# Attention scores and row maxima from float32r operands of 52 rows a head, two heads in 64-row tiles

### What is the reference?

```python
q = (x @ Wq).reshape(B, T, nh, hd).transpose(0, 2, 1, 3)      # nh = hd = 16; k and v alike
attn = jnp.einsum('bhqd,bhkd->bhqk', q, k) / jnp.sqrt(jnp.float32(hd))
attn = attn + bias[None, :, None, :]                          # slopes[:, None] * (arange(T) - 511)
masked = jnp.where(causal[None, None], attn, jnp.finfo(jnp.float32).min)
probs = jax.nn.softmax(masked, axis=-1)
out = jnp.einsum('bhqk,bhkd->bhqd', probs, v).transpose(0, 2, 1, 3).reshape(B, T, C) @ Wo
...
x = x + _layernorm(attention(_layernorm(x)))
x = x + _layernorm(experts(_layernorm(x)))                    # c = top-2 softmax weights
# h = silu(x @ W1[e]) * (x @ W3[e]); y = h @ W2[e]
```

### What was edited?

Q and K are split into two float32 parts, rounded for float32r, in place of three bfloat16 parts. Three products of 16 rows, two rows for the maximum and two for the bias make 52 rows a head. One head of a pair lies in rows 0 to 51 and the other in rows 64 to 115 of the same operand, so that a product reads only one 64-row half of the array; the halves alternate from head to head. The 128x128 masks are added as two 64-row products instead of one of 128 rows. The maxima are turned by eight float32r products instead of four in bfloat16, and written to Q by two instructions instead of four. In the projection the split takes one VectorE operation instead of three. V is stored at 17 columns a head, not 32.

```diff
-Q_PARTS = (1, 1, 2, 0, 0, 0)
-K_PARTS = (0, 1, 0, 0, 1, 2)
-PROD = len(Q_PARTS) * HD
-MAXROW = PROD
-ROWS = PROD + 6
-PART_ROWS = 3 * HD
+HALF = P // 2
+HH, HP = 2, 2
+MAXROW = 2 * HD
+LAST_PART = MAXROW + 4
+ROWS = LAST_PART + HD
+VW = HD + 1
+V_PITCH = HPG * VW + 32 - VW
...
-    k_rows = np.ones((G, 6, HPG, T), bf16)
-    for n, part in enumerate((high, mid, low)):
-        k_rows[:, 3 + n] = part.reshape(G, HPG, T)
-    q_rows = np.zeros((6, HPG, CH), bf16)
...
+    high = twelve_bits(bias)
+    k_rows = np.ones((G, HH, 4, HP, T), f32)
+    for n, part in enumerate((high, bias - high)):
+        k_rows[:, :, 2 + n] = part.reshape(G, HP, HH, T).transpose(0, 2, 1, 3)
+    q_rows = np.zeros((4, HP, CH), f32)
+    q_rows[2:] = 1
     future = np.triu(np.ones((P, P), f32), 1) * f32(-1e30)
-    masks = np.stack([np.eye(P, dtype=f32), future, future.T]).astype(bf16)
+    halves = [m.reshape(2, HALF, P).transpose(1, 0, 2) for m in (np.eye(P, dtype=f32), future, future.T)]
+    masks = np.stack([np.concatenate([m, m]) for m in halves]).astype(bf16)
...
+            pool.dma_start(operands.q_rows.bitcast(F32R), q_rows).then_inc(rows_in, 16)
+            pool.dma_start(operands.k_rows.bitcast(F32R), k_rows).then_inc(rows_in, 16)
             pool.wait_ge(weights_in, 48)
             for w, raw in zip(w_sb, w_raw):
                 for k in range(KC):
-                    last = pool.tensor_copy(w[:, k, :].rearrange("p (g d h) -> p g h d", g=G, d=HD),
-                                            raw[:, k, :].rearrange("p (g h d) -> p g h d", g=G, d=HD))
+                    for a in range(HH):
+                        last = pool.tensor_copy(
+                            w[:, k, :].rearrange("p (g a d b) -> p a g b d", g=G, a=HH, d=HD)[:, a],
+                            raw[:, k, :].rearrange("p (g b a d) -> p a g b d", g=G, a=HH, d=HD)[:, a])
...
-                pool.memset(v_st[s][:, :, :, HD:HD + 1], 1.0)
-                last = pool.memset(v_st[s][:, :, :, HD + 1:32], 0.0)
+                last = pool.memset(v_st[s][:, :, :, HD:VW], 1.0)
...
                     pass_wait(sp, passed)
-                    store = (q_parts, k_parts)[t // 2]
-                    for gg in range(2):
-                        dst = store[2 * (t % 2) + gg, 0:PART_ROWS, :, bass.ds(n * CH, CH)].rearrange(
-                            "(part d) h t -> (d h) part t", d=HD)
-                        sp.dma_start(dst, parts[s][64 * gg:64 * gg + 64, t, :, :]).then_inc(qk_stored[s], 16)
+                    store = (q_parts, k_parts)[t // 2].rearrange("part g a d b t -> (g a d b) part t")
+                    sp.dma_start(store[(t % 2) * P:(t % 2 + 1) * P, :, bass.ds(n * CH, CH)],
+                                 parts[s][:, t, :, :]).then_inc(qk_stored[s], 16)
...
-                    base = n * SPLIT_STEPS + 2 * t
                     dve.wait_ge(high_ready, n * 4 + (t + 1))
                     nc.vector.scalar_tensor_tensor(
-                        out=rest[:], in0=qk_ps[:, t, :], scalar=SCALE if t < 2 else 1.0,
-                        in1=parts[s][:, t, 0, :], op0=ALU.mult, op1=ALU.subtract).then_inc(split_step, 1)
-                    dve.wait_ge(split_step, base + 1)
-                    nc.vector.tensor_copy(parts[s][:, t, 1, :], rest[:]).then_inc(split_step, 1)
-                    dve.wait_ge(split_step, base + 2)
-                    nc.vector.tensor_tensor(parts[s][:, t, 2, :], rest[:], parts[s][:, t, 1, :],
-                                            ALU.subtract).then_inc(split_done, 1)
-                    dve.wait_ge(split_done, n * 4 + (t + 1) + ONE)
+                        out=parts[s][:, t, 1, :].bitcast(F32R), in0=qk_ps[:, t, :], scalar=SCALE if t < 2 else 1.0,
+                        in1=parts[s][:, t, 0, :], op0=ALU.mult, op1=ALU.subtract).then_inc(split_done, 1)
...
-                    nc.scalar.activation(parts[s][:, t, 0, :], qk_ps[:, t, :], ACT.Copy,
+                    nc.scalar.activation(parts[s][:, t, 0, :].bitcast(F32R), qk_ps[:, t, :], ACT.Copy,
...
-        self.k_sb = kit.sb("a_k", [P, HPG, T], BF16)
-        self.q_sb = [kit.sb(f"a_q{s}", [P, HPG, CH], BF16) for s in range(EARLY)]
+        self.k_sb = kit.sb("a_k", [P, HP, T])
...
-        self.masks_sb = [kit.sb(f"a_mask{n}", [P, P], BF16) for n in range(3)]
+        self.masks_sb = [kit.sb(f"a_mask{n}", [P, 2, P], BF16) for n in range(3)]
         self.masks_in = kit.sem("a_masks_in")
+        self.ident = kit.sb("a_ident", [P, P])
+        self.ident_ready = kit.sem("a_ident_ready")
...
-        for part in range(3):
-            first, times = Q_PARTS.index(part), Q_PARTS.count(part)
-            src = self.q_parts[g, part * HD:(part + 1) * HD, :, tok]
-            eng.dma_start(dst[first * HD:(first + times) * HD, :, :],
-                          src.unsqueeze(0).broadcast_to([times, HD, HPG, CH])).then_inc(done, 16)
-        eng.dma_start(dst[PROD:ROWS, :, :], self.q_rows).then_inc(done, 16)
+        for a in range(HH):
+            r0 = a * HALF
+            eng.dma_start(dst[r0:r0 + MAXROW, :, :], self.q_parts[0, g, a, :, :, tok].unsqueeze(0).broadcast_to(
+                [2, HD, HP, CH])).then_inc(done, 16)
+            eng.dma_start(dst[r0 + MAXROW:r0 + LAST_PART, :, :], self.q_rows).then_inc(done, 16)
+            eng.dma_start(dst[r0 + LAST_PART:r0 + ROWS, :, :], self.q_parts[1, g, a, :, :, tok]).then_inc(done, 16)
     def load_k(self, eng, g, n):
         tok = slice(n * CH, (n + 1) * CH)
-        for r0, r1 in ((0, 2 * HD), (2 * HD, PART_ROWS), (PART_ROWS, PROD)):
-            eng.dma_start(self.k_sb[r0:r1, :, tok], self.k_parts[g, 0:r1 - r0, :, tok]).then_inc(self.k_in[n], 16)
-        eng.dma_start(self.k_sb[PROD:ROWS, :, tok], self.k_rows[g, :, :, tok]).then_inc(self.k_in[n], 16)
+        done = self.k_in[n]
+        for a in range(HH):
+            r0 = a * HALF
+            eng.dma_start(self.k_sb[r0:r0 + MAXROW, :, tok], self.k_parts[:, g, a, :, :, tok]).then_inc(done, 16)
+            eng.dma_start(self.k_sb[r0 + MAXROW:r0 + LAST_PART, :, tok], self.k_rows[g, a, :, :, tok]).then_inc(done, 16)
+            eng.dma_start(self.k_sb[r0 + LAST_PART:r0 + ROWS, :, tok], self.k_parts[0, g, a, :, :, tok]).then_inc(done, 16)
...
-        v_sb = kit.sb("a_v", [P, NT, HPG * 32])
+        v_sb = kit.sb("a_v", [P, NT, V_PITCH])
...
-        ident, mask_q, mask_k = operands.masks_sb
+        eye_halves, mask_q, mask_k = operands.masks_sb
+        ident = operands.ident
...
-        max_rest = kit.sb("a_max_rest", [P, TPC, HPG])
-        max_cols = kit.sb("a_max_cols", [P, TPC, HPG, 32], BF16)
+        max_cols = kit.sb("a_max_cols", [P, TPC, HP, P])
+        cols = [max_cols[:].rearrange("p j b (a e) -> p j b a e", a=HH)[:, :, :, :, MAXROW + part] for part in range(2)]
...
-            eng.dma_start(v_sb[:, n * TPC:(n + 1) * TPC, :],
+            eng.dma_start(v_sb[:, n * TPC:(n + 1) * TPC, 0:HPG * VW],
...
             pe.wait_ge(operands.masks_in, 48)
+            pe.wait_ge(operands.ident_ready, 1)
...
+            def add_mask(out, mask, a, half):
+                rows = slice(a * HALF, (a + 1) * HALF)
+                return nc.tensor.matmul(out, eye_halves[rows, half, :], mask[rows, half, :], start=False, stop=half == 1)
...
             def max_unit(slot, c, kc, j, hp):
                 diagonal = kc == c % NCH
                 width = (j + 1) * P if diagonal else CH
-                for hh in range(2):
-                    h = 2 * hp + hh
-                    last = nc.tensor.matmul(mx_ps[slot][:, hh, 0:width], q_sb[c % SLOTS_Q][0:ROWS, h, j * P:(j + 1) * P],
-                                            k_sb[0:ROWS, h, kc * CH:kc * CH + width], start=True, stop=not diagonal)
-                    if diagonal:
-                        last = nc.tensor.matmul(mx_ps[slot][:, hh, width - P:width], ident[:], mask_q[:],
-                                                start=False, stop=True)
+                for a in range(HH):
+                    rows = slice(a * HALF, a * HALF + ROWS)
+                    last = nc.tensor.matmul(mx_ps[slot][:, a, 0:width],
+                                            q_sb[c % SLOTS_Q][rows, hp, j * P:(j + 1) * P].bitcast(F32R),
+                                            k_sb[rows, hp, kc * CH:kc * CH + width].bitcast(F32R), start=True,
+                                            stop=not diagonal)
+                for half in range(2 if diagonal else 0):
+                    for a in range(HH):
+                        last = add_mask(mx_ps[slot][:, a, width - P:width], mask_q, a, half)
                 last.then_inc(max_ready, 1)
             def turn(slot):
-                for j in range(TPC):
-                    last = nc.tensor.matmul(mx_ps[slot][:, 0, j * P:(j + 1) * P],
-                                            max_cols[:, j, :, :].rearrange("p h e -> p (h e)"), ident[:],
-                                            start=True, stop=True)
+                for b in range(HP):
```

(116 more changed lines are left out.)

### What does the profiler show before the change?

How to read it: one execution, slowest core, us unless ns; L and a number is a source line. 1 busy time by engine, 2 the same in 40 slices (tenths; PEclk the granted TensorE clock), 3 DMA queues, 4 the chain that set the end, 5 groups by cost and what they waited for, 6 DMA issues and landing times. The chain is left out here.

```text
span 2554.5 us, 40917 instructions
## 1 busy us (share of the span) xinstructions
PE 2281.1 (89%) x12842; PEld 948.8 (37%) x12843; DVE 1652.5 (65%) x2595; ACT 1459.3 (57%) x2885; POOL 184.6 (7%) x223
## 2 busy tenths in 40 slices
PE   8789999998999999899999989999987859999990
PEld 4433333322333332233333233333226736666660
DVE  8688888745888875488886558888505733333336
ACT  3246666776677677667767767777784511111115
POOL 1000000000000000000000000000001721111110
PEclk9889999999999999899999999999998779999995
DMA  7731111133111113211111220000005311111116
GB/s 222 229 98 72 56 50 61 51 104 115 72 61 62 61 56 91 76 48 34 37 36 37 79 71 22 12 5 5 5 1 185 128 55 45 45 45 45 44 41 199
DMA packets 120454, 176.32 MB, mean 69 GB/s; under 512 B 10688, under 2 KB 95936, under 8 KB 115552
## 3 DMA queue, kind: packets, MB, share of 16 engines
q1 hardware_dynamic: 104656, 103.76, 13.6%
q0 software_dynamic: 15632, 70.41, 7.6%
HBM read 83.71 MB, written 90.42 MB: 68 GB/s over the span
## 5 line engine op out<-in xcount | busy, mean ns | idle before, releaser
L740 DVE TENSOR_REDUCE a_part_max<-a_mx_ps 128x2 f32<-128x1024 f32 (+3 forms) x1152 | 1255.9, 1133 | 434.6 <-PE a_mx_ps L612 228.2
L719 ACT ACTIVATE a_p<-a_st_ps 128x512 f32<-128x512 f32 (+3 forms) x2304 | 1154.4, 564 | 513.4 <-PE a_st_ps L673 363.9
L673 PE MATMUL a_st_ps<-a_q,a_k 102*128 102x512 bf16 (+3 forms) x2304 | 735.3, 370 | 35.2 <-ACT a_p L719 20.9
L612 PE MATMUL a_mx_ps<-a_k,a_q 102*128 102x512 bf16 (+3 forms) x2304 | 676.9, 369 | 91.9 <-DVE a_part_max L740 45.1
L658 PE MATMUL a_ot_ps<-a_p,a_v 128*32 128x512 f32 (+3 forms) x4608 | 579.1, 575 | 3.8 <-ACT a_o L709 1.5
L673 PEld LDWEIGHTS a_st_ps<-a_q,a_k 102*128 102x128 bf16 x2304 | 205.6, 98 | 685.4 <-ACT a_p L719 475.5
L612 PEld LDWEIGHTS a_mx_ps<-a_k,a_q 102*128 102x128 bf16 x2304 | 207.2, 99 | 322.9 <-DVE a_part_max L740 128.5
L1345 ACT ACTIVATE e_act_gate<-e_gate_ps 128x512 f32<-128x512 f32 x71 | 42.4, 597 | 338.7 <-PE e_gate_ps L1289 338.7
L1376 DVE TENSOR_TENSOR e_hidden<-e_up_ps,e_act_gate 128x512 f32<-128x512 f32 x71 | 49.1, 692 | 184.8 <-PE e_up_ps L1289 184.8
L658 PEld LDWEIGHTS a_ot_ps<-a_p,a_v 128*32 128x32 f32 x4608 | 91.2, 108 | 203.6 <-ACT a_p L719 149.2
L1289 PE MATMUL e_gate_ps<-w,e_xsT 128*128 x284 | 135.2, 599 | 1.3 <-DVE e_xsT L1370 1.3
(11 more groups left out here) (141 smaller groups left out, 1251.2 us busy)
## 6 DMA issues: line engine op xcount, KB each, us to landing
table_x<-a_zeros POOLq DMA_DIRECT2D x37, 1032.0 KB, 4.4
w<-L_ffn_W POOLq DMA_DIRECT2D x24, 512.0 KB, 4.2
e_xs<-table_x SPq DMA_DIRECT2D x71, 129.0 KB, 2.3
v_aug<-p_v SPq DMA_DIRECT2D x16, 512.0 KB, 4.4
a_v<-v_aug SPq DMA_DIRECT2D x32, 256.0 KB, 3.4
o_heads<-a_o SPq DMA_DIRECT2D x32, 256.0 KB, 4.9
m_y<-chosen_y SPq DMA_DIRECT2D x16, 512.0 KB, 5.8
c_o<-o_heads SPq DMA_DIRECT2D x7, 1024.0 KB, 6.1
```

The lines of the kernel that those rows point to most:

```text
L612: last = nc.tensor.matmul(mx_ps[slot][:, hh, 0:width], q_sb[c % SLOTS_Q][0:ROWS, h, j * P:(j + 1) * P], k_sb[0:ROWS, h, kc * CH:kc * CH + ...
L673: last = nc.tensor.matmul(st_ps[:, u % SLOTS_ST, q0:CH], k_sb[0:ROWS, h, b * P:(b + 1) * P], q_sb[c % SLOTS_Q][0:ROWS, h, q0:CH], start=Tr ...
L719: nc.scalar.activation(probs[s % SLOTS_P][:, h, q0:CH], st_ps[:, (s * HPG + h) % SLOTS_ST, q0:CH], ACT.Exp).then_inc(probs_ready, 1)
L740: nc.vector.tensor_reduce(part_max[:, HPG * j + 2 * hp:HPG * j + 2 * hp + 2, kc], mx_ps[EVENT["unit", c, i] % 2][:, :, 0:width], AX.X, ALU ...
```

### How long did it take before?

| | us |
|---|---|
| median of 3 runs | 2563.2 |
| lowest to highest | 2554.69 to 2563.4 |
| the profiled execution's time, by its span | 2554.5 |
| TensorE matmuls busy | 2281.1 (89%) |
| VectorE busy | 1652.5 (65%) |
| ScalarE busy | 1459.3 (57%) |
| first exponential starts, last starts | 149.9, 1914.4 |

### What was predicted before the run?

Attention was taken as bound by TensorE's fixed-order queue coupling it with VectorE and ScalarE, with floors of 1255.9 us (VectorE) and 1154.4 us (ScalarE). Savings of 120 us in steps and about 40 us elsewhere gave 2395 us, range 2270 to 2540.

### Did it help?

Change in run time: +4.2%.

After the change the kernel takes 2670.31 us (median of 4 runs, 2665.76 to 2672.93); beside it the kernel before took 2560.78 us. The ratio is 1.0424, with a 95% interval of 1.0402 to 1.0447: 4.2% slower.

A forecast was written before the change was run, and what follows sets the result against it.

The forecast's parts named there:

- products that overlap: Attention: if the array's two halves overlap, the pairs of a maximum unit save 0.43 us a dense step; score products less.
- time per product at an unchanged clock: TensorE in attention: a second 512-column product adds 0.21 us, so the eight of a dense step cost 1.7 us.
- The gain that was counted: Attention steps: about 0.25 us on some 370 dense steps and 0.15 us on the other 200, 120 us together.
- the price of float32r: Score and maximum products: the gain assumed that a float32r product streams like bfloat16, with no extra time counted.
- The way to be slower: Float32r streams like float32: 4608 paired products take 2190 us against 990, kernel near 3700 us; chance of slower 0.12.
- Writing the maxima into Q: Fewer row writes: one part of about 40 us more, counted with shorter splitting and projection split, less longer turn and masks.
- The V products and the reductions: Attention: the change leaves the V products, 1.07 us a step, and every reduction as they are.
- shorten the projection: Shorter projection split: one part of about 40 us more, counted with fewer row writes and shorter splitting.

### Why was the prediction wrong?

The forecast was 2395 us, 2270 to 2540, with TensorE relieved by products that overlap. The time was 2670.3 us, and the kernel became slower.

**The cause.** Products that read 52 rows of the array let TensorE's granted clock fall from 2.4 to 1.2 GHz for 472 us of attention, against 63 us before. What shows it: the kernel before, with nothing altered but that its score and maximum products read 52 of their 102 rows, took 3989 us instead of 2558 us, at a clock of 0.50 through all of attention and with TensorE busy 60 of 60 us in the stretch read. What it cost: of the 576 attention steps (128 keys for four heads each), the 128 in which the clock fell took 147 us longer than the same steps before, and the other 448 took 40 us less; together that is the 107 us by which attention grew. After the change the clock fell above all where the plan has no maximum units, so that score products (mostly waiting singly for ScalarE) and V products were all that TensorE did. There a step went from 2.39 to 4.07 us. In dense steps, where pairs of 52-row products overlap, the clock mostly stayed at 1.00. With full rows in the steps without units alone, the stretch after the last unit came back to full clock and shortened from 135 to 90 us, and the kernel took 2633 us, 37 us less.

**The step that failed: time per product at an unchanged clock.** The prediction counted the columns that TensorE would no longer stream (0.21 us a product), made of them 0.25 us on some 370 dense steps and 0.15 us on the other 200, and left the granted clock out of the sum. It did not ask whether half-filled products would keep that clock. In the last stretch, after the last reduction, the clock before was 0.96 and a step 2.39 us; after the change it was 0.52, and the stretch lost 52 us (83.7 to 135.2 us from the last reduction to the last exponential). The other 55 us of the 107 in attention came before the last reduction.

**The gain that was counted was for the most part not there at full clock either.** It should have been 120 us over all steps. The 448 steps that kept the clock gained 40 us, 0.09 us a step. The overlap is real: a pair took 0.50 us, as long as one product. But the prediction put the price of float32r at nothing ("if a float32r product streams like bfloat16"), and float32r took most of the overlap's worth away. With every score and maximum product over full rows, nothing overlapping, masks of the same shape and a clock of 0.952, the kernel took 2780 us, 217 us more than before. In steps at clock 1.00 without mask products, a step took 3.03 us before, 3.26 us in this kernel and 2.92 us after the change: without overlap float32r costs 0.23 us, and the step with overlapping pairs is 0.34 us shorter again. In steps with mask products the three are 3.01, 3.52 and 2.96 us, with two mask products in place of one in the second and third. Where the price comes from is seen in a step without units, 2.62 instead of 2.39 us: a float32r product hands over its result after 0.50 us instead of 0.39, twice in the step's chain. Its weight load takes 0.18 to 0.19 us at full clock instead of 0.098; what this adds in dense steps, and what the eight turning products cost, was not measured. These are steps that kept the clock; a run with overlapping pairs and the clock held everywhere is missing, so the worth of the overlap over the whole kernel stays open.

**The way to be slower was the wrong one.** The prediction's one way to a slower kernel was that float32r streams like float32, at 0.95 us for a 512-column product in two instructions. Each float32r product is one instruction of 0.50 us, and successive ones over full rows started 0.23 us apart, against 0.21 in bfloat16. The Trainium skill, page "TensorEngine Tiling (Array Packing)", section "Theoretical Speedup", gives up to 2x for two tiles of 64 rows; a pair in the time of one product agrees. The Trainium skill says on the same page, section "Key Properties", that a change of tiling mode drains the engine. The runs fit this: masks left in 64-row tiles behind 116-row products cost 2897 - 2780 = 117 us against masks over 128 rows.

**What held.** Writing the maxima into Q takes ScalarE 65.0 us instead of 75.2. The V products and the reductions are unchanged at full clock (1.06 us for eight, 1132 ns each). In the first 90 us VectorE is busy 46.8 instead of 75.9 us, since the split has one operation instead of three, but the first exponential starts at 152.7 instead of 149.9 us, so less VectorE work did not shorten the projection.

### What carries over to other kernels?

Before products are cut to fewer rows, look where the kernel leaves TensorE little else to do, and read the granted clock there after the change: a saving at the old clock can come back as twice the time per product. Where a chain of waits sets the step, count the time until a product's result is there, not the spacing of products in a full queue. In an experiment that changes the shape of some products, change the masks that follow them as well.

### What did the runs show of the hardware?

TensorE was busy 60.00 of 60 us at a clock of 0.50, with 52-row products; with the same products over 102 rows the clock was 1.00 at 57.6 of 60 us. The busy share alone thus did not tell the clock of these two stretches. The clock was also hard to win back locally: full rows in 70 of 576 steps took the time at half clock from 472 to 322 us, nearly all of it in the last of four groups, while the first three kept 268 of 290 us. At full clock a float32r weight load of 128 columns took 184 ns on average with 52 rows and 188 ns with 116 rows, and a bfloat16 one 98 ns with 102 rows: here it went by the data type, not by the rows. Of two overlapping 52-row products, the second started some 4 ns after the first; over full rows, successive products started 0.23 us apart.
